# FFN input and norms with features on partitions, elu on four node blocks per instruction

**Profile.** How to read it: one execution, slowest core, us unless ns; L and a number is a source line. 1 busy time by engine, 2 the same in 40 slices (tenths; PEclk the granted TensorE clock), 3 DMA queues, 4 the chain that set the end, 5 groups by cost and what they waited for, 6 DMA issues and landing times. The chain is left out here.

```text
span 8588.2 us, 116637 instructions
## 1 busy us (share of the span) xinstructions
PE 4918.6 (57%) x24735; PEld 3874.5 (45%) x24736; DVE 4903.7 (57%) x12102; ACT 1670.4 (19%) x7079; POOL 5478.2 (64%) x5451
## 2 busy tenths in 40 slices
PE   3433333333365666666666756666666652469994
PEld 2333333333343444444444534444444442449994
DVE  7722222222236777777777877777777777853335
ACT  3400000000021111111111611111111112353331
POOL 0177777777736777777777077777777767605552
PEclk9999999999986777777777777777787776559997
DMA  5411111111124555555555245555555540212226
GB/s 187 156 26 26 26 26 26 26 26 26 26 58 110 133 132 133 133 133 133 133 132 131 65 117 132 133 133 133 133 133 132 133 111 28 93 53 70 70 70 211
DMA packets 489094, 834.64 MB, mean 97 GB/s; under 512 B 120075, under 2 KB 333320, under 8 KB 482374
## 3 DMA queue, kind: packets, MB, share of 16 engines
q0 software_dynamic: 232576, 551.37, 25.4%
q1 hardware_dynamic: 243156, 269.74, 10.7%
q10 hardware_dynamic: 13298, 12.80, 0.4%
HBM read 751.38 MB, written 82.11 MB: 97 GB/s over the span
## 5 line engine op out<-in xcount | busy, mean ns | idle before, releaser
L707 POOL DMA_INDIRECT gat_rows<-gat_table,gat_idx x3328 | 3202.1, 962 | 1040.6 <-issue 900.9
L771 PE MATMUL gat_ps_sum<-gat_msg,gat_hot 128*128 128x260 f32 x6656 | 2401.7, 523 | 1097.0 <-DVE feat L790 1092.5
L771 PEld LDWEIGHTS gat_ps_sum<-gat_msg,gat_hot 128*128 128x128 f32 x6656 | 1645.5, 259 | 1471.9 <-DVE gat_msg L824 1114.5
L707 POOL DMA_INDIRECT gcn_rows<-gcn_table,gcn_idx x1664 | 1570.7, 944 | 857.7 <-issue 505.1
L771 PE MATMUL gcn_ps_sum<-gcn_rows,gcn_hot 128*128 128x64 f32 x3328 | 809.4, 425 | 1295.0 <-issue 945.8
L771 PEld LDWEIGHTS gcn_ps_sum<-gcn_rows,gcn_hot 128*128 128x128 f32 x3328 | 740.9, 328 | 1363.6 <-issue 1363.6
L790 DVE SCALAR_TENSOR_TENSOR feat<-gcn_ps_sum,in_first,feat 128x64 f32 x416 | 118.1, 284 | 1637.9 <-PE gcn_ps_sum L771 1637.9
L814 DVE TENSOR_TENSOR gat_logit<-gat_rows,gat_near 128x16 f32<-128x16 f32 x832 | 147.8, 178 | 1129.6 <-DMA gat_rows<-gat_table,gat_idx 1121.4
L756 PEld LDWEIGHTS gat_ps_near<-gat_tab,gat_hot_t 128*128 128x128 bf16 x6656 | 267.5, 102 | 897.6 <-issue 738.7
L756 PE MATMUL gat_ps_near<-gat_tab,gat_hot_t 128*128 128x24 bf16 x6656 | 312.6, 178 | 540.1 <-DVE gat_hot L802 536.2
L802 DVE TENSOR_TENSOR gat_hot<-gat_count,mod_t 128x512 f32<-128x512 f32 x832 | 566.4, 681 | 0.0
(11 more groups left out here) (319 smaller groups left out, 6975.8 us busy)
## 6 DMA issues: line engine op xcount, KB each, us to landing
gat_mod<-mod_rows SPq DMA_DIRECT2D x832, 128.0 KB
gi_mods<-mod_rows SPq DMA_DIRECT2D x52, 1024.0 KB, 4.6
gat_rows<-gat_table,gat_idx POOLq DMA_INDIRECT x3328
gcn_rows<-gcn_table,gcn_idx POOLq DMA_INDIRECT x1664, 2.4
gat_table<-feat SPq DMA_DIRECT2D x28, 910.0 KB, 4.2
mix_rows<-y_rows SPq DMA_DIRECT2D x98, 256.0 KB, 5.1
xn_rows<-ffi_z SPq DMA_DIRECT2D x7, 1792.0 KB, 6.7
out_dram<-feat ACTq DMA_DIRECT2D x48, 256.0 KB
```

Of the source, the lines that this page charges most:

```text
L707: pool.indirect_dma_start(B["rows"][:, c, k, :], None, table, bass.IndirectOffsetOnAxis(ap=B["idx"][:, c, k:k + 1], axis=0)).then_inc(rows ...
L771: mm = pe.matmul(B["ps_sum"][b][:, 0:width], B["hot"][:, j, k, :], rhs, start=(k == 0), stop=(k == CH - 1))
```

**Old kernel.**

| What | Value |
|---|---|
| time, median of 3 runs | 8609.02 us (8606.26 to 8611.03) |
| the profiled execution: its time, its span | 8589.99 us, 8588.2 us |
| mean granted TensorE clock | 0.831 |
| busy: PE, PEld, DVE, ACT, POOL | 57%, 45%, 57%, 19%, 64% |
| L707 POOL, gathers of the GAT edges, x3328 | 3202.1 us busy |
| L1631, L1621, L1626 POOL, FFN input, x7 each | 80.3, 65.1, 57.7 us busy |
| L1663 DVE, 128x14 elements, x7 | 46.1 us busy, 6581 ns each |
| L1678 DVE, z + beta, x7 | 57.5 us busy |
| L1466 ACT, exponential of 128x128, x196 | 84.8 us busy, 484 ns each |
| L1473 ACT, block out of PSUM 128x264, x196 | 76.0 us busy, 388 ns each |
| L1012 DVE, self messages 128x25088, x2 | 52.6 us busy |

**Computes.**

```python
h = relu(gcn_conv(layernorm(x), ...));  h = batch_norm(h, g0, beta0)
h = gat_conv(h, W1, ...);               h = elu(batch_norm(h, g1, beta1))
h = gat_conv(h, W2, ...);               h = elu(batch_norm(h, g2, beta2))
x = x + h                               # batch_norm: mean and variance over the 12500 nodes, per feature
xn = norm(layernorm(x)) * gamma + beta  # per node, over its 256 features
logits = xn @ Wr + br                   # 8 experts, the two best are taken
y = sum over the two experts of weight * (gelu(xn @ W1[e] + b1[e]) @ W2[e] + b2[e])
out = x + y
```

**Patch.**

- `build_batch_norm` is gone. Its work is done by `norm_programs`, which holds the DVE, ACT and PE programs that stood in `build_layer_input` (L1359 to L1489), word for word, and is now called from the FFN input too; so `feat` is turned in place there as well.
- `build_ffn_input` is written anew: 25 groups of four blocks in place of 7 of 14. elu(y) is taken as min(exp(y), 1) + relu(y) - 1 with scale and shift as per-partition scalars of two activations; TensorE turns the result back to nodes on partitions, and VectorE subtracts 1 and adds x as it reads PSUM. Statistics' small operations are done for four groups at once, one square root in place of two. The rows are stored without gamma and beta. GpSimd has no work but two memsets.
- gamma and beta are applied as per-partition scalars after the transposes: in the router's copies out of PSUM, and in the experts' `feed`.
- `build_layer_input`: line, clip, unite and expo work on four blocks per instruction, three ring slots in place of four of one block each; four PSUM buffers for the product in place of two.
- `build_edges`: the self messages' weights are copied to PSUM first, and the product reads them there.
- `load_columns` loads five more vectors at the kernel's start.

Lines removed from functions shown above are left out here.

```diff
@@ -977,6 +978,7 @@
         G = general_buffers(T, gat)
         if gat:
             B["weight"] = [G["ps_rel"], G["ps_as"]]
+            own = T.ps("ps_own")[:, 0:S.NW * HEADS].rearrange("p (w h) -> p w h", h=HEADS)
         fast = fast_edges(L, M, K, S, B, table, mod_rows, width, gat)
         slow = any_edges(L, M, K, S, B, G, table, width, gat)
         begun = M.sem(L + "self_messages")
@@ -1008,10 +1010,12 @@
                 dve.wait_ge(begun, 1)
                 if gat:
+                    dve.tensor_copy(own, K["feat"][:, 0:S.NW, FEAT:ROW]).then_inc(begun, 1)
+                    dve.wait_ge(begun, 2)
                     body = K["feat"][:, 0:S.NW, 0:FEAT].rearrange("p w (h f) -> p w h f", h=HEADS)
-                    dve.tensor_tensor(body, body, K["feat"][:, 0:S.NW, FEAT:ROW].unsqueeze(3).to_broadcast(
-                        [P, S.NW, HEADS, HID]), ALU.mult).then_inc(begun, 1)
-                    dve.wait_ge(begun, 2)
+                    dve.tensor_tensor(body, body, own.unsqueeze(3).to_broadcast([P, S.NW, HEADS, HID]),
+                                      ALU.mult).then_inc(begun, 1)
+                    dve.wait_ge(begun, 3)
                 either(dve, fast["dve"], slow["dve"])
             if gat:
...
+def norm_programs(T, M, K, S, L, layer, F, gat):
...
+def build_layer_input(nc, L, M, K, S, layer, F, elu, W, a_src, a_dst, table):
...
+        shf = T.sb("shf", [P, SLOTS, QW, KP * P])
+        ex = T.sb("ex", [P, SLOTS, QW, KP * P])
+        stage = T.sb("stage", [P, SLOTS, QW, KP * P])
...
             @block.vector
             def _(dve):
...
+                def line(q):
+                    to = shf if elu else stage
+                    if elu:
+                        wait(dve, staged, q - (SLOTS - 1))
+                    elif q >= SLOTS:
+                        dve.wait_ge(product, last(q - SLOTS))
+                    for k in range(KP):
+                        ins = dve.tensor_scalar(some(to, q, k), feat[0:KF, four(q), k * P:(k + 1) * P],
                                                 scale[0:KF, k:k + 1], shift[0:KF, k:k + 1], ALU.mult, ALU.add)
                     ins.then_inc(shifted, 1)
...
+                def clip(q):
+                    dve.wait_ge(exped, q + 1)
+                    dve.tensor_scalar(some(ex, q), some(ex, q), 1.0, 1.0, ALU.min, ALU.subtract).then_inc(clipped, 1)
+                def unite(q):
+                    dve.wait_ge(shifted, q + 1)
+                    dve.wait_ge(clipped, q + 1)
+                    if q >= SLOTS:
+                        dve.wait_ge(product, last(q - SLOTS))
+                    dve.tensor_tensor(some(stage, q), some(ex, q), some(shf, q), ALU.max).then_inc(staged, 1)
+                turns(NQ, [(clip, 0), (line, 1), (unite, 0)] if elu else [(line, 0)])
...
+                def expo(q):
+                    wait(act, staged, q - (SLOTS - 1))
                     for k in range(KP):
...
+                        ins = act.activation(some(ex, q, k), feat[:, four(q), k * P:(k + 1) * P], ACT.Exp,
...
+                def place(q):
+                    for n in range(four(q).start, four(q).stop):
+                        act.wait_ge(product, n + 1)
+                        act.activation(feat[:, n, 0:WIDE], ps_o[n % 4][:, 0:WIDE], ACT.Copy).then_inc(placed, 1)
+                turns(NQ, ([(expo, 2)] if elu else []) + [(place, 0)])
...
+                    pe.wait_ge(staged if elu else shifted, q + 1)
+                    for j, n in enumerate(range(four(q).start, four(q).stop)):
+                        wait(pe, placed, n - 3)
                         for k in range(KP):
...
+def build_ffn_input(nc, M, K, S, x, Wr, br, z_rows):
...
+                def load(q):
+                    wait(sp, taken, 2 * (q - SLOTS + 1))
+                    w0, w1 = four(q).start, min(four(q).stop, NW - 1)
+                    sp.dma_start(xr[:, q % SLOTS, 0:w1 - w0, :],
+                                 x[w0 * P:w1 * P, :].rearrange("(w p) f -> p w f", p=P)).then_inc(x_in[q % SLOTS], 16)
+                    if four(q).stop == NW:
+                        sp.dma_start(xr[0:TAIL, q % SLOTS, count(q) - 1, :], x[(NW - 1) * P:N, :]).then_inc(x_in[q % SLOTS], 16)
+                def store(q):
+                    sp.wait_ge(normed, q + 1)
+                    rows = z_rows[four(q).start * P:four(q).stop * P, :].rearrange("(w p) f -> p w f", p=P)
+                    sp.dma_start(rows, z[:, q % Z, 0:count(q), :]).then_inc(stored[q % Z], 16)
+                turns(NQ, [(load, BQ + 2 + SLOTS), (store, 0)])
...
             @block.vector
             def _(dve):
                 link = Chain(dve, step)
+                def unite(q):
+                    s, n = q % SLOTS, count(q)
+                    dve.wait_ge(exped, q + 1)
+                    dve.wait_ge(linear_in, q + 1)
+                    dve.scalar_tensor_tensor(out=ex[:, s, 0:n, :], in0=ex[:, s, 0:n, :], scalar=1.0,
+                                             in1=pos[:, s, 0:n, :], op0=ALU.min, op1=ALU.add).then_inc(united, 1)
+                def join(q):
+                    dve.wait_ge(x_in[q % SLOTS], x_count(q))
+                    for i, (w0, w1) in enumerate(pairs(q)):
+                        n = 2 * q + i
+                        dve.wait_ge(back, n + 1)
+                        ps = ps_b[n % 2][:, 0:(w1 - w0) * FEAT].rearrange("p (w f) -> p w f", f=FEAT)
+                        a = w0 - four(q).start
+                        ins = dve.scalar_tensor_tensor(out=feat[:, w0:w1, 0:FEAT], in0=ps, scalar=-1.0,
+                                                       in1=xr[:, q % SLOTS, a:a + w1 - w0, :], op0=ALU.add,
+                                                       op1=ALU.add)
+                        ins.then_inc(taken, 1)
+                def spread(q):
+                    dve.wait_ge(taken, min(2 * q + 2, -(-NW // 2)))
+                    for w in range(four(q).start, four(q).stop):
+                        ins = dve.bn_stats(st[:, w, :], feat[:, w, 0:FEAT])
+                    if q % BQ != BQ - 1 and q != NQ - 1:
+                        return
                     link(ins)
...
+                    b = batch(q // BQ)
+                    spread_of(dve, link, st[:, b, :], mean[:, b], var[:, b])
                     dve.sem_inc(varied, 1)
+                def norm_rows(q):
+                    if q % BQ == 0:
+                        dve.wait_ge(rooted, q // BQ + 1)
+                        b = batch(q // BQ)
+                        link(dve.reciprocal(rstd[:, b], std[:, b]))
+                    wait(dve, turned, 2 * (q - Z + 1))
+                    wait(dve, stored[q % Z], 16 * (q // Z))
+                    for w in range(four(q).start, four(q).stop):
+                        ins = dve.tensor_scalar(z[:, q % Z, w - four(q).start, :], feat[:, w, 0:FEAT], mean[:, w:w + 1],
                                                 rstd[:, w:w + 1], ALU.subtract, ALU.mult)
                     ins.then_inc(normed, 1)
...
+                turns(NQ, [(unite, 1), (spread, -1), (join, 0), (norm_rows, -BQ - 1)])
+                dve.wait_ge(params, 32)
+                dve.wait_ge(scored, NW)
+                for i in range(2):
...
             @block.scalar
             def _(act):
+                norm["act"](act)
+                def expo(q):
+                    s, n = q % SLOTS, count(q)
+                    wait(act, back, min(2 * (q - SLOTS + 1), -(-NW // 2)))
+                    for k in range(2):
+                        ins = act.activation(ex[:, s, 0:n, k * P:(k + 1) * P], feat[:, four(q), k * P:(k + 1) * P],
+                                             ACT.Exp, scale=scale[:, k:k + 1], bias=shift[:, k:k + 1])
+                    ins.then_inc(exped, 1)
+                def positive(q):
+                    s, n = q % SLOTS, count(q)
+                    wait(act, united, q - SLOTS + 1)
+                    for k in range(2):
+                        ins = act.activation(pos[:, s, 0:n, k * P:(k + 1) * P], feat[:, four(q), k * P:(k + 1) * P],
+                                             ACT.Relu, scale=scale[:, k:k + 1], bias=shift[:, k:k + 1])
+                    ins.then_inc(linear_in, 1)
+                def roots(q):
+                    if q % BQ == BQ - 1 or q == NQ - 1:
+                        b = batch(q // BQ)
+                        act.wait_ge(varied, q // BQ + 1)
+                        act.activation(std[:, b], var[:, b], ACT.Sqrt, scale=1.0 + EPS, bias=tiny[:, 0:1]
+                                       ).then_inc(rooted, 1)
+                def copies(q):
+                    for k in range(2):
+                        m = 2 * q + k
+                        act.wait_ge(turned, m + 1)
+                        wait(act, scored, four(q - 1).stop if q else 0)
+                        act.activation(zt[:, k, 0:count(q), :], ps_z[k][:, 0:count(q) * P].rearrange(
```

(213 more changed lines are left out.)

452 lines of the change are left out of this document (63 added, 389 removed).

**Outcome.** Change in run time: -3.0%.

The kernel after takes 8350.5 us (median of 4 runs, 8338.2 to 8354.5), the kernel before 8609.2 us beside it; the ratio is 0.9697, 95% interval 0.9681 to 0.9714. That is 258.7 us less, inside the predicted range, 30 us above the predicted 8320. The profiled execution after took 8338.22 us, its span is 8336.5 us, its mean granted clock 0.841.

What follows compares the result with a forecast made beforehand. The prediction took VectorE and GpSimd waiting on each other before routing as the cost, and priced the new loop mainly by VectorE. Savings 233 + 24 + 4 + 28 = 289 us gave 8320 us, range 8265 to 8385.

Steps and rivals of the forecast that it cites:

- wait for each other's queues: Second GAT layer's edges to routing, before: VectorE and GpSimd pass 14 blocks back and forth, one's queues waiting; 479 us.
- The size of the stretch: Norm and FFN input, between the second GAT layer's edges and routing: 479 us falls to 245, 233 less.
- the FFN loop: FFN input, 25 turns of four blocks: VectorE 135 us, ScalarE near 130; 168 us with filling, draining and handovers.
- may bind instead: FFN input: TensorE, with 16 transposes and 8 products a turn at half clock, might set the limit; no time given.
- The norm: Start of the stretch before routing: norm transposed in place takes 70 us, plus 7 for the stage's boundary.
- Second GAT layer's input: Its 105 us loop, VectorE and ScalarE over 97% busy: four blocks per instruction save fixed cost, about 24 us.
- The first GAT layer's input: First GAT layer's input stage: the change saves little there, 4 us.
- The experts' scaling: Experts, after routing: scaling on VectorE is hidden behind TensorE.
- Self messages: Both GAT layers' edges: weights in PSUM free GpSimd's gathers; some 14 us saved per layer, 28 if it holds.
- The way to a slower kernel: Three-slot rings make engines take turns, 16 us per four blocks in FFN input, 7 in second layer's: about 8680 us.

**Why the prediction was right in its sum, and where its terms failed.**

**Main cause.** The kernel became 258.7 us faster because the stretch between the second GAT layer's last edges and routing, norm and FFN input, fell from 478.8 to 266.2 us, 212.6 of the 251.7 us by which the two profiled spans differ. A run shows about a third of that to be the end of a mutual blocking: before, VectorE's operations with two inputs in SBUF stood still while GpSimd worked (14 elements a partition in 7.65 us, the next such operation 0.17). Moving GpSimd's work in the old kernel onto VectorE, 110 us of passes more, made the stretch 71.6 us shorter and the kernel 72 us faster (8525.9 against 8598.0); VectorE's own operations of before became 151 us shorter by it. The other 141 us come with the rewriting: VectorE's busy time falls by another 127.5 us, from 329.9 in that run to 202.4, as twelve groups of operations over the whole data, 310 us together, became six of 198. That second part is read from the two traces; it was not taken apart. The prediction had VectorE and GpSimd wait for each other's queues and did not price the blocking. It did not need to: it took the new stretch from rows that were not stretched by it (407, 408 and 3892 ns).

The Trainium skill, page "SBUF — State Buffer", section "Who interferes with whom", states that a VectorE instruction with two SBUF inputs contends with a GpSimd instruction that reads SBUF, and that one with at most one SBUF input, outside the two-port modes, does not. The traces agree: such operations were stretched before (11.45 us for z + beta, 3.88 once GpSimd had no work), and the statistics, with one SBUF input, were not (407 ns with GpSimd at work beside some of them, 410 once it had none).

**The size of the stretch, predicted 245 us, measured 266: the failed step.** The prediction priced the FFN loop at 168 us by VectorE's 135 us with an allowance for filling, draining and handovers, and left TensorE as a remark that it "may bind instead". VectorE's busy time in the loop was 134.2 us, just as priced, though partly by luck: by their groups unite and join took 61.9 us in place of 55, the small operations about 10 in place of 15. ScalarE's was 123.7 against an estimated 130. But TensorE was busy 163.5 of the loop's 196 us, at a granted clock of 0.53, and one turn of four blocks was its 6.72 us, half of it weight loads and products of 8 columns for the router. So the loop took 28 us more than priced (another execution of the same code had a stretch of 257.4 us, 9 less). Leaving out half of the router's product shortened the stretch to 232.9 us, with VectorE then busy 112.4 of 116 us in the loop's middle, so TensorE was the pacer. Without the norm's 70.2 us that is a loop of 162.7 us: the price by VectorE, 168 with its allowance of 33, was sound for a loop that VectorE paces, and what the sum lacked was TensorE's time at the granted clock. The norm, predicted as 70 us and 7 for the stage's boundary, took 70.2 with it.

**Second GAT layer's input, predicted 24 us, measured 13.** VectorE and ScalarE were relieved as expected, each from over 102 us to under 68 in the loop. The step left out TensorE, though its row from before already had it busy for 102 of 105 us: after the change it is busy 87 of 92 us, at a granted clock of 0.96. That TensorE now sets the pace there is likely by this, but no run tests it. The first GAT layer's input, predicted 4, gave 1.4: in 92 us of it TensorE is busy 86.6, at 0.50. The experts' scaling, predicted to be hidden, was: from routing to the end the kernel takes 1049.8 us, before 1049.1.

**Self messages, predicted 28 us, measured 27.6.** The prediction had their product hold up GpSimd's gathers as long as the weights lie in SBUF. With the weights in PSUM the gather beside the product takes 0.97 us instead of 25.83, and sixteen gathers are out before the product ends. Putting the weights back into SBUF made the kernel about 29 us slower (ratio 0.9731 instead of 0.9697) and brought back a gather of 25.84 us.

**The way to a slower kernel, engines taking turns on three-slot rings at 16 us for four blocks in the FFN input and 7 in the second layer's, did not come.** TensorE went through a turn of the FFN input every 6.72 us, its records filling ten of ten microseconds in the loop, and the second layer's 25 turns took 92 us, 3.7 each.

**What stays open.** How the 141 us divide between fewer passes and finer turns. In the old scheme without GpSimd work, leaving out two of VectorE's eight passes (gamma and beta, whose results are then missing) cut its busy time by 53 us but the stretch by only 20.5, as TensorE's work for whole groups of 14 blocks came last, at a granted clock of 0.50. Halving the groups on top of that gave 2.6 us: VectorE's idle time fell by 20.4 us and its busy time grew by 17.8. Neither alone yields the gain in the old scheme; fewer passes with turns of four blocks in the old layout was not tried.

**What to carry to other kernels.**

When work is taken from one engine, price the stretch by every engine that is left, and for TensorE use the duration at the clock granted in that stretch: here VectorE's busy time came as priced, and the loop still took 28 us more than priced, because TensorE paced it. An operation that takes 7.65 us at one place and 0.17 us at the next with the same shape is waiting on something: look for what the neighbouring engine does at that moment, before optimizing its work. Work that an idle engine does "for free" may cost more than doing it on the busy one, and copying one small operand to PSUM can be enough to separate two engines, as with the gather that went from 25.83 us to 0.97.

**What the runs showed of the hardware that was not expected.**

A TensorE whose records fill 10.00 of 10.00 us stayed at a granted clock of 0.50, the lower level of 1.2 GHz, in the FFN loop, with transposes and products of 8 columns. With the router's weights padded with zeros from 8 to 128 columns, sixteen times the products' columns, the granted clock in the loop's middle was 0.87, and 0.94 in the drain; a turn's sixteen product instructions took 1.95 us instead of 3.42, its eight transposes 1.16 instead of 1.95, and the stretch 232.6 us instead of 266.2. The kernel took 8312.1 us, ratio 0.9667 instead of 0.9697, as much gained by computing more as by leaving out half of the product (0.9667). Between executions of the same FFN code the stretch took 266.2 us at a mean clock of 0.53 and 257.4 at 0.57.
